# A recommendation kernel's start: loads in fewer, larger arrays on two queues, VectorE's first work in another order, and buffers cleared by engines in place of a copy

**Trace summary.** One profiled execution on the slowest core, in us unless ns is written; L12 is line 12 of the kernel. 1 busy time (PEld: TensorE's weight loads), 2 busy tenths in 40 slices (PEclk: granted clock), 3 DMA queues, 4 the chain that ended last, 5 costly groups with the idle time before them and its releaser, 6 DMA issues. The chain is left out here.

```text
span 276.6 us, 6084 instructions
## 1 busy us (share of the span) xinstructions
PE 238.5 (86%) x2277; PEld 224.7 (81%) x2277; DVE 193.1 (70%) x388; ACT 152.7 (55%) x290; POOL 167.1 (60%) x175
## 2 busy tenths in 40 slices
PE   0887703983699999999999999999999999999986
PEld 0444603982599998999899989999999999999975
DVE  3559899999999239955994699289919982970000
ACT  1377153653465639664766465756656664776303
POOL 4778777778877777777777777777777700000000
PEclk9999785999569999999999999999999999999999
DMA  7898210123210222223312321232213321101200
GB/s 212 231 285 284 63 14 12 14 67 61 61 17 12 64 45 46 61 64 59 73 16 64 66 63 24 56 65 63 36 45 66 61 53 18 41 4 50 42 18 1
DMA packets 23707, 17.97 MB, mean 65 GB/s; under 512 B 7842, under 2 KB 22195, under 8 KB 23436
## 3 DMA queue, kind: packets, MB, share of 16 engines
q1 hardware_dynamic: 17692, 14.85, 20.1%
q0 software_dynamic: 5376, 2.76, 6.8%
q10 hardware_dynamic: 624, 0.16, 0.3%
HBM read 10.01 MB, written 0.00 MB: 36 GB/s over the span
## 5 line engine op out<-in xcount | busy, mean ns | idle before, releaser
L457 POOL DMA_INDIRECT emb<-in_tbl,ids_now x168 | 166.3, 990 | 53.9 <-issue 50.0
L865 PE MATMUL ring<-bd,pairs 128*91 128x108 f32 (+1 forms) x1024 | 99.6, 259 | 13.2 <-DVE bd L570 13.2
L865 PEld LDWEIGHTS ring<-bd,pairs 128*91 128x91 f32 (+1 forms) x1024 | 97.6, 168 | 14.5 <-issue 14.5
L729 ACT ACTIVATE prod<-ring 91x432 f32<-91x432 f32 (+1 forms) x128 | 67.4, 529 | 29.3 <-PE ring L865 29.0
L583 DVE TENSOR_TENSOR pairs<-own,xe 128x896 f32<-128x896 f32 (+1 forms) x64 | 54.1, 912 | 0.4
L879 PE MATMUL z_ps<-prod,vt 128*128 128x128 f32 x416 | 52.3, 286 | 1.9 <-DMA extra_sb<-prod 1.2
L879 PEld LDWEIGHTS z_ps<-prod,vt 128*128 128x128 f32 x416 | 50.2, 201 | 3.9 <-issue 2.2
L729 ACT ACTIVATE bd<-xe 32x416 f32<-32x416 f32 x48 | 46.2, 963 | 10.1 <-DVE xe L560 8.6
L508 DVE TENSOR_SCALAR chosen<-ids_across,row_of 125x640 bf16<-125x640 int32 x64 | 51.0, 869 | 0.0
L516 DVE TENSOR_REDUCE emb<-h_ps 128x160 f32<-128x480 f32 x8 | 5.2, 656 | 38.4 <-PE h_ps L904 29.1
L1027 PE MATMUL ring<-w1s,w2t 128*128 128x365 f32 x52 | 18.9, 519 | 9.5 <-DMA w2t<-in_L_rec_W 8.1
(11 more groups left out here) (65 smaller groups left out, 158.8 us busy)
## 6 DMA issues: line engine op xcount, KB each, us to landing
emb<-in_tbl,ids_now POOLq DMA_INDIRECT x168
ids_across<-in_picked_ids SPq DMA_DIRECT2D x8, 320.0 KB, 3.7
extra_sb<-prod SPq DMA_DIRECT2D x24, 78.0 KB
bd<-bd SPq DMA_DIRECT2D x1, 1728.0 KB, 8.3
prod<-prod SPq DMA_DIRECT2D x8, 175.5 KB
w2t<-in_L_rec_W SPq DMA_DIRECT2D x1, 1216.0 KB, 8.5
cross_sb<-prod SPq DMA_DIRECT2D x72, 6.5 KB
prod<-prod SPq DMA_DIRECT2D x8, 143.0 KB
```

Of the source, the lines that this page charges most:

```text
L457: pool.indirect_dma_start(out=emb[par][:, K * f:K * f + K], out_offset=None, in_=tables[f][:, :], in_offset=bass.IndirectOffsetOnAxis(ap=i ...
L729: return nc.scalar.activation(dst, src, ACT.Copy)
L865: mm = pe.matmul(tile_bank(t, m)[0:ROWS[x], u * NJ * NG:(u + 1) * NJ * NG], pairs[:, s, ROW0[x]:ROW0[x] + ROWS[x]], bd[par][:, s].rearrang ...
```

**Old kernel.**

| what | value |
|---|---|
| median of three runs | 277.87 us |
| the profiled execution | 278.77 us |
| its span in the profile | 276.6 us |
| TensorE matmul busy | 238.5 us (86%) |
| VectorE busy | 193.1 us (70%) |
| GpSimd busy | 167.1 us (60%) |
| ScalarE busy | 152.7 us (55%) |
| HBM read | 10.01 MB, 36 GB/s over the span |

**Reference program.**

```python
e = stack([tbl_f[ids[:, f]] for f in range(26)], axis=1)       # (1024, 26, 32), f32
x1 = einsum('bik,bjk,hij->bhk', e, e, W1) + b1[None, :, None]  # W1 (128, 26, 26)
x2 = einsum('bik,bjk,hij->bhk', x1, e, W2) + b2[None, :, None] # W2 (128, 128, 26)
z = concatenate([x1, x2], axis=1).sum(-1)                      # (1024, 256)
h = concatenate([z, dense_ctx], axis=1)                        # (1024, 272)
h = maximum(h @ W_top1 + b_top1, 0)                            # 512
h = maximum(h @ W_top2 + b_top2, 0)                            # 256
y = h @ W_top3
```

**Modification.** Seven arrays for the upper layers become three, the five small tables become one (padded from 125 to 128 partitions), W1 and b1 become one; ids, W_top1 and W_top2 are laid out per partition on the host. ScalarE's queue takes W1, the small tables, the dense part of W_top1 and the columns of biases; SyncE's takes the rest, in another order. `bd[1]` is no longer copied from `bd[0]` by a DMA: ScalarE clears it and VectorE sets its ones. VectorE clears `bd[0]` ahead of its wait for the ids. In tile 0, ScalarE alone fills `bd` for the second set. `fold_a` and `split_dense_weights` change places, and the picks of tile 0 stand ahead of field 17 of the fills in place of field 23.

```diff
-PICK0_BEFORE = 23
+PICK0_BEFORE = 17
...
-        wt3_sb = sb("wt3_sb", [P, C2])
-        bt1_sb = sb("bt1_sb", [P, C1])
-        bt2_sb = sb("bt2_sb", [P, C2])
-        b2_sb = sb("b2_sb", [P, 1])
+        columns_sb = sb("columns_sb", [P, C1 + C2 + C2 + 1])
         b2k = sb("b2k", [P, 1])
+        zero = sb("zero", [P, 1])
...
-        w1_sb, staged = staged[:, 0:NF * NF], staged[:, NF * NF:]
-        whole = staged[0:CHUNK_ROWS, 0:PICKED * CHUNKS * K].rearrange("p (f c k) -> p f c k", c=CHUNKS, k=K)
+        w1_b1, staged = staged[:, 0:NF * NF + 1], staged[:, NF * NF + 1:]
+        w1_sb, b1_sb = w1_b1[:, 0:NF * NF], w1_b1[:, NF * NF:]
+        tables_sb = staged[:, 0:PICKED * CHUNKS * K]
+        whole = tables_sb[0:CHUNK_ROWS].rearrange("p (f c k) -> p f c k", c=CHUNKS, k=K)
...
-            sp.dma_start(ids_sb[:], ids.rearrange("(t p) f -> p t f", p=P)).then_inc(ids_in, 16)
-            sp.dma_start(w1_sb, w1.rearrange("i p q -> i (p q)")).then_inc(w1_in, 16)
-            with nc.allow_non_contiguous_dma(reason="one value per partition"):
-                sp.dma_start(w1s[:, ONE:ONE + 1], b1.rearrange("(i o) -> i o", o=1)).then_inc(w1_in, 16)
+            def spread_ids(t):
+
+                sp.dma_start(ids_across[:, :, 0:P], picked_ids[t].partition_broadcast(P)).then_inc(across_in, 16)
+
+            sp.dma_start(ids_sb[:].rearrange("p t f -> p (t f)"), ids).then_inc(ids_in, 16)
             for i, (j0, j1) in enumerate(W2_PARTS):
                 sp.dma_start(w2t[:, j0:j1, :], w2[:, j0:j1, :]).then_inc(w2_in[i], 16)
-            for f in range(PICKED):
-                table = tables[FETCHED[0] + f]
-                sp.dma_start(whole[:, f], table.rearrange("(p c) k -> p c k", c=CHUNKS)).then_inc(tables_in, 16)
-
-            def spread_ids(t):
-
-                sp.dma_start(ids_across[:, :, 0:P], picked_ids[t].partition_broadcast(P)).then_inc(across_in, 16)
-
-            spread_ids(0)
+                if i == 0:
+                    spread_ids(0)
             sp.dma_start(dense_sb, dense).then_inc(dense_in, 16)
-            sp.dma_start(wt1d_sb, wt1_dense).then_inc(mlp_in, 16)
-            sp.dma_start(wt1_sb[:], wt1[0:2 * P, :].rearrange("(c p) n -> p c n", p=P)).then_inc(mlp_in, 16)
-            sp.dma_start(wt2_sb[:], wt2.rearrange("(c p) n -> p c n", p=P)).then_inc(mlp_in, 16)
-            with nc.allow_non_contiguous_dma(reason="one value per partition"):
-                sp.dma_start(wt3_sb[:], wt3.rearrange("(c p) o -> p (c o)", p=P)).then_inc(mlp_in, 16)
-                sp.dma_start(bt1_sb[:], bt1.rearrange("(c p) -> p c", p=P)).then_inc(mlp_in, 16)
-                sp.dma_start(bt2_sb[:], bt2.rearrange("(c p) -> p c", p=P)).then_inc(mlp_in, 16)
-                sp.dma_start(b2_sb[:], b2.rearrange("(h o) -> h o", o=1)).then_inc(mlp_in, 16)
-
-            sp.wait_ge(ones_set, NG)
-            sp.dma_start(bd[1][:], bd[0][:]).then_inc(bd_copied, 16)
...
+            nc.vector.memset(zero[:], 0.0).then_inc(zero_ready, 1)
             nc.vector.memset(pairs[:, :, ONE:ONE + 1], 1.0)
+            nc.vector.memset(bd[0][:], 0.0).then_inc(cleared_vec, 1)
+            nc.vector.memset(w1s[:, ONE_A:AW], 0.0)
             dve.wait_ge(ids_in, 16)
             for t in range(2):
                 copy_ids(t, t)
-            def prepare_bd():
-
-                nc.vector.memset(bd[0][:], 0.0).then_inc(cleared_vec, 1)
-                dve.wait_ge(cleared_vec, 1)
+
+            def set_ones(par):
+
                 for g in range(NG):
-                    nc.vector.memset(bd[0][K * g:K * g + K, :, ONE_SLOT, g], 1.0).then_inc(ones_set, 1)
+                    nc.vector.memset(bd[par][K * g:K * g + K, :, ONE_SLOT, g], 1.0).then_inc(ones_set, 1)
+
+            dve.wait_ge(cleared_vec, 1)
+            set_ones(0)
             def split_tables():
-                dve.wait_ge(tables_in, 16 * PICKED)
+                dve.wait_ge(tables_in, 16)
...
-            nc.vector.memset(w1s[:, ONE_A:AW], 0.0)
-            dve.wait_ge(w1_in, 32)
+            dve.wait_ge(w1_in, 16)
+            nc.vector.tensor_copy(w1s[:, ONE:ONE + 1], b1_sb)
...
-            prepare_bd()
+            dve.wait_ge(bd_cleared, 1)
+            set_ones(1)
             dve.wait_ge(rows_counted, 1)
             nc.vector.tensor_copy(row_of[:], row_ids[:]).then_inc(rows_ready, 1)
             split_tables()
...
-                if x == 1:
-
-                    if isinstance(t, int) and t == 0:
-                        dve.wait_ge(bd_copied, 16)
+                first = isinstance(t, int) and t == 0
+                if x == 1 and not first:
+
                     for g in range(BD_BY_SCALAR, NG):
                         last = nc.vector.tensor_copy(bd_part(par, 1, g), own_fields(1)[K * g:K * g + K])
                     last.then_inc(bd_by_vector, 1)
...
-                dve.wait_ge(mlp_in, MLP_LOADS * 16)
+                dve.wait_ge(dense_in, 32)
...
-            split_dense_weights()
+            fold_a()
             add_parts(0, 0)
             form_pairs(0, 0, 0)
-            fold_a()
+            split_dense_weights()
             form_pairs(1, 0, 0)
...
+            act.dma_start(w1_b1, w1).then_inc(w1_in, 16)
+            act.dma_start(tables_sb, small_tables).then_inc(tables_in, 16)
+            act.dma_start(wt1d_sb, wt1_dense).then_inc(dense_in, 16)
+            act.dma_start(columns_sb[:], columns).then_inc(mlp_in, 16)
+            act.wait_ge(zero_ready, 1)
+            copy(bd[1][:].rearrange("p s j g -> p (s j g)"), zero[:].broadcast_to([P, NS * NJ * NG])).then_inc(bd_cleared, 1)
             for j in range(NF):
                 if j == NF // 2:
-                    act.wait_ge(dense_in, 16)
+                    act.wait_ge(dense_in, 32)
...
-            act.wait_ge(bd_copied, 16)
+            act.wait_ge(ones_set, 2 * NG)
             fill_block_diagonal(0, 0, 0)
-            fill_block_diagonal(1, 0, 0, 0, BD_BY_SCALAR)
+            fill_block_diagonal(1, 0, 0)
...
-                        pe.wait_ge(bd_by_vector, t + 1)
+                        if not (isinstance(t, int) and t == 0):
+                            pe.wait_ge(bd_by_vector, t)
...
+    small = np.zeros((P, PICKED, CHUNKS, K), np.float32)
+    for i, f in enumerate(fields[NA - PICKED:NA]):
+        small[:CHUNK_ROWS, i] = np.asarray(inputs[f"tbl_{f}"]).reshape(CHUNK_ROWS, CHUNKS, K)
...
+    columns = dram("columns", np.concatenate([by_rows(np.asarray(inputs[n]).reshape(-1, 1))[:, :, 0] for n in
+                                              ("b_top1", "b_top2", "W_top3", "L0_rec_b2")], 1))
```

More of the change, by code:

```diff
@@ L206, in emptied_s_at, with dlrm_kernel @@
     return fills_before(t) + m + 1
-def dlrm_kernel(nc, dense, ids, picked_ids, tables, wt1, wt1_dense, bt1, wt2, bt2, wt3, w1, b1, w2, b2, out):
+def dlrm_kernel(nc, dense, ids, picked_ids, tables, small_tables, wt1, wt1_dense, wt2, columns, w1, w2, out):
     DD, BATCH = dense.shape
     NT = BATCH // P
-    H1, H2 = wt1.shape[1], wt2.shape[1]
+    H1, H2 = wt1.shape[2], wt2.shape[2]
     C1, C2 = H1 // P, H2 // P
-    MLP_LOADS = 7
+    MLP_LOADS = 3
     assert NT % 2 == 0 and NT >= 4 and NFILL % RING == 0 and DD == P
@@ L255, in dlrm_kernel @@
         h2_sb = sb("h2_sb", [P, C2, P])
+        bt1_sb, bt2_sb = columns_sb[:, 0:C1], columns_sb[:, C1:C1 + C2]
+        wt3_sb, b2_sb = columns_sb[:, C1 + C2:C1 + 2 * C2], columns_sb[:, C1 + 2 * C2:C1 + 2 * C2 + 1]
         v = sb("v", [P, NF * VS])
@@ L294, in dlrm_kernel @@
         picked = sem("picked")
-        bd_copied = sem("bd_copied")
+        zero_ready, bd_cleared = sem("zero_ready"), sem("bd_cleared")
         w1_folded = sem("w1_folded")
@@ L363, in _ @@
         def _(sp):
-            sp.dma_start(ids_sb[:], ids.rearrange("(t p) f -> p t f", p=P)).then_inc(ids_in, 16)
-            sp.dma_start(w1_sb, w1.rearrange("i p q -> i (p q)")).then_inc(w1_in, 16)
-            with nc.allow_non_contiguous_dma(reason="one value per partition"):
-                sp.dma_start(w1s[:, ONE:ONE + 1], b1.rearrange("(i o) -> i o", o=1)).then_inc(w1_in, 16)
+            def spread_ids(t):
+                sp.dma_start(ids_across[:, :, 0:P], picked_ids[t].partition_broadcast(P)).then_inc(across_in, 16)
+            sp.dma_start(ids_sb[:].rearrange("p t f -> p (t f)"), ids).then_inc(ids_in, 16)
             for i, (j0, j1) in enumerate(W2_PARTS):
                 sp.dma_start(w2t[:, j0:j1, :], w2[:, j0:j1, :]).then_inc(w2_in[i], 16)
-            for f in range(PICKED):
-                table = tables[FETCHED[0] + f]
-                sp.dma_start(whole[:, f], table.rearrange("(p c) k -> p c k", c=CHUNKS)).then_inc(tables_in, 16)
-            def spread_ids(t):
-                sp.dma_start(ids_across[:, :, 0:P], picked_ids[t].partition_broadcast(P)).then_inc(across_in, 16)
-            spread_ids(0)
-            sp.dma_start(dense_sb, dense).then_inc(dense_in, 16)
-            sp.dma_start(wt1d_sb, wt1_dense).then_inc(mlp_in, 16)
```

(38 more changed lines are left out.)

**Predicted.** VectorE was taken to bound the kernel until V's packing ends at 71.0 us; an earlier split (7 us), copies left out (1.80) and the exchange (minus 0.3) gave 8.5 us together, predicting 269.3 us, range 266 to 273.5.

**After the run.** The edit saved 3.4% of the run time.

The changed kernel takes 269.03 us (median of 10 runs, 266.69 to 269.78), beside 278.11 us for the kernel before (10 runs, 276.06 to 281.35): 9.08 us less. The ratio of the mean times is 0.9655, 95% interval 0.961 to 0.9699, which is 9.6 us of 278; one slow run of the kernel before, of 281.35 us, is left out of it. The ratios of the experiments are formed in the same way.

A forecast was written before the change was run, and what follows sets the result against it.

The forecast's parts named there:

- The start of the split: VectorE's split of the small tables: starts at about 10 instead of 17, tables landing near 9; gain 7 us.
- The 1.80 us of copies: VectorE leaves tile 0's two block-diagonal copies to ScalarE, which has idle time; gain 1.80 us.
- The exchange of the fold and the dense weights: V fold (2.84 us) and dense weights, in the shadow of the picks, change places on VectorE: about even, minus 0.3.
- The gathers: Gathers at 1.25 us each start half a microsecond later and end just ahead of need.
- The sum of 8.5 us: Earlier split, two copies left out and the exchange, together 8.5 us gained on VectorE before V's packing ends.
- TensorE's products: TensorE's products start about 6 us earlier but end before V's packing, so the packing still decides.
- the other side: TensorE's fills come late, holding VectorE 7 us or more; ends at 278 us; slower by over 2% given 0.02.
- The clock: Slow clock behind TensorE's stall for V's packing: a shorter stall may save part of it; counted as nothing.

**Why the prediction was right.**

**The main cause: the small tables reach VectorE 10 us earlier, and VectorE's unbroken chain carries that to the end.** The forecast said that VectorE limits the kernel until V is packed, that it had waited for the tables, and that what it wins there reaches the end. Before, it waited 4.88 us for them, until 17.01 us; after, they are in at 6.7 us and VectorE begins with them at 8.99 us. V's packing ends 9.05 us earlier and the median fell by 9.08 us. With the tables' load alone moved to the last place of SyncE's queue, the changed kernel took 276.23 us beside 279.05 of the kernel before, and 7.83 us of the 9.05 at the packing were given back. The place in the queue alone is not all of it: the kernel before, with its table loads moved ahead of W2 and the picks earlier, took 275.68 us. There the tables were in at 12.5 us only, VectorE was busy until 12.26, and W2 came late. What brings the tables in by 6.7 us, the second queue or the one larger array, is not shown; both came with the change.

**The start of the split: right, a little low.** The forecast had tables near 9 us, VectorE free at 9 to 10, and a gain of 7 us. The tables came at 6.7 us and VectorE was free at 8.99, so VectorE's own queue decided and not the load; the one-hot rows start 7.97 us earlier. The tables' landing time was mis-sized by 2.3 us, and it did not matter, since the load was no longer the last to come. What made the gain 1 us too low was VectorE's own work ahead of the split, put at 10 us in the sum.

**The 1.80 us of copies: right.** Leaving two block-diagonal copies of tile 0 to ScalarE was to win their 1.80 us. From the transposes of tile 0's second set to the next one-hot rows VectorE took 7.39 us before and 5.43 after, 1.96 less. With the two copies alone back on VectorE, TensorE's first products started 0.73 us earlier and the packing still ended 2.67 us later, 2.0 us of it behind the gathers: VectorE's chain decides when the packing ends, not TensorE's start. In time the two kernels cannot be told apart with certainty (271.37 us beside 269.03, with intervals of the ratios that overlap).

**The exchange of the fold and the dense weights: about even, as said.** It was put at minus 0.3 us. Behind the one-hot rows VectorE now had 2.86 us of folding in place of 3.13 of dense weights, and in the next stretch 3.25 us of dense weights in place of 2.75 of folding: minus 0.23. Another 0.45 us was won between the end of that work and the first transposes: a pause of 0.51 us ahead of them is gone. The forecast did not have it, and no run tells what ended it. The picks ran at the full clock after the change (1.86 us for 40 matmuls, and 3.36 before, for the most part at the half clock), but they also started later behind the one-hot rows (7.72 us after those began, and 6.52 before), so that VectorE's wait for them stayed as it was (0.49 and 0.46).

**The gathers: the step that missed.** The forecast had GpSimd's gathers start half a microsecond later and end just ahead of need, at no cost. They cost 1.14 us. The first one started 1.04 us later, and the reason is the load of the ids, which took 3.7 us to land and not 2.7. These are the first gather before, the same after, and the landing times of the ids before and after (last column):

```profile
4.55 1.10 POOL L457 DMA_INDIRECT emb<-in_tbl,ids_now  x1 [2.98 <-DVE ids_now L474]
...
5.59 1.10 POOL L445 DMA_INDIRECT emb<-in_tbl,ids_now  x1 [4.02 <-DVE ids_now L462]
```

```profile
ids_sb<-in_ids SPq DMA_DIRECT2D x1, 104.0 KB, 2.7
...
ids_sb<-in_ids SPq DMA_DIRECT2D x1, 104.0 KB, 3.7
```

VectorE's clear of the first buffer, which now stands ahead of its copy of the ids, is not the reason: with the clear moved behind W1's sums VectorE waited for the ids until 4.45, and the first gather started at 5.55. The last gather of tile 0 started 0.77 us later than before, at 32.61, which is near the forecast. The larger part of the miss is on VectorE's side. By the forecast's own terms it would have come to the gathers 6.7 us earlier than before, at 35.5; it came at 34.04 and waited until 35.18. So the wait took back most of what the earlier split and the shorter stretch behind the picks had won beyond the forecast. It is also what is left to win on this path: as long as the gathers end where they do, whatever makes VectorE earlier is lost at it.

The sum of 8.5 us is 0.55 under the 9.05 at the packing: the start of the one-hot rows was 0.97 too low, the copies 0.16, the exchange 0.07, and 0.49 came from stretches that the forecast did not have, against 1.14 for the gathers. The terms of VectorE's chain, from the two traces:

| stretch of VectorE's chain | before | after | gain |
|---|---|---|---|
| to the start of the one-hot rows | 22.53 | 14.56 | 7.97 |
| to the first set's transposes | 11.09 | 10.37 | 0.72 |
| to the second set's transposes | 8.61 | 10.25 | -1.64 (1.14 of it the gather wait) |
| to the next one-hot rows | 7.39 | 5.43 | 1.96 |
| to the last packing copies | 20.98 | 20.94 | 0.04 |
| sum | 70.60 | 61.55 | 9.05 |

**TensorE's products and the other side: right.** TensorE's products were to start about 6 us earlier and still end before the packing: 45.72 before, 40.07 after, and TensorE waits 2.29 us for the packing. The feared way to lose it all, TensorE's fills of V coming late, did not happen: they started at 8.42 us and not 8.12. It does happen when the tables stand ahead of W2 on the one old queue: the fills then started at 13.78 us, and that kernel won 2.9 us only.

**The clock: left out of the sum, and it was nil between the two profiles,** 8.70 us before (the row below) and 8.60 after for the 52 interaction matmuls behind the stall.

```profile
74.74 8.70 PE L879 MATMUL z_ps<-prod,vt 128*128 128x128 f32 x52 [0.64 <-ACT vt L729]
```

It is not nil as such: with VectorE's clear moved behind W1's sums the packing ended 1.95 us later, and the kernel took 269.43 us, within the noise of 269.03, and in its trace the same 52 matmuls ran in 6.07 us. What the clear's place is worth in time is therefore open; in the chain it is 1.95 us.

**What to carry to other kernels.**

Find the engine whose chain is unbroken up to the point where the steady part begins, and look at what it first waits for: a load that is small beside the others can be the first in need, and here its early arrival carried 7.83 of the 9.05 us. When such a wait is removed, price the next supplier of that engine at its new start time, here the gathers, since their slack shrinks by the whole gain. And measure a change of this size by where the chain ends in the trace, because the clock behind a stall hid 2.5 us here.

**What was not expected of the hardware.**

**One program gets different shares of the half clock.** Of the 12 executions of the changed kernel on record, the four with a mean granted clock of 0.974 had spans of 264.5 to 265.2 us and the five with 0.962 had 267.0 to 267.8, 2 to 3 us more; the other three, at 0.967 and 0.968, had 266.9 to 267.8. At what time the clock rose in each is not known, since only one of them has a trace. Two kernels can be compared by their traces: ahead of the fall to the half clock (1.2 GHz) TensorE had stood idle for the packing in both, and the rise to 2.4 GHz came during busy matmuls, but in the window 70 to 72 us in one kernel and 66 to 68 in another whose stall ended only 2 us later (64.00 against 62.04). The Trainium skill (TensorE: Matmul & The Clock Gate, Part 1) says that the window in which activity is watched runs free of the kernel's start, so that the moment of transition varies; the traces agree as far as they show the moment moving between two kernels, and the 12 executions as far as their mean clock differs.

**GpSimd's gather instructions can be slow while VectorE splits the tables or folds V.** The timeline of GpSimd in the changed kernel during the split (8.99 to 14.6 us), beside 0.94 us as a rule:

```profile
9.51 1.16 POOL L445 DMA_INDIRECT emb<-in_tbl,ids_now  x1 [0.30 <-issue]
...
10.98 1.39 POOL L445 DMA_INDIRECT emb<-in_tbl,ids_now  x1 [0.30 <-issue]
...
12.68 2.09 POOL L445 DMA_INDIRECT emb<-in_tbl,ids_now  x1 [0.30 <-issue]
...
15.07 0.95 POOL L445 DMA_INDIRECT emb<-in_tbl,ids_now  x1 [0.30 <-issue]
```

Before, the longer ones (1.41, 1.38 and 2.08 us) began at 17.25, 18.96 and 20.65, inside the split from 17.01 to 22.6; with the tables last they began at 18.34, 19.80 and 21.50, inside the split from 17.74. They move with the split in every kernel. In the changed kernel all beside the one-hot rows, from 14.56 to 20.9, took 0.94 or 0.95 us, and one beside the fold of V took 3.94 us, at 53.93. Two of the three longer ones of the split end just behind one of VectorE's casts to bf16: in the changed kernel at 12.37 and 14.77, where the casts end at 12.26 and 14.64, and in the kernel before at 20.34 and 22.73, behind casts that end at 20.23 and 22.62. The Trainium skill (SBUF — State Buffer, Terms) says that VectorE and GpSimd share a pair of SBUF ports that one of them holds for a whole instruction while the other is blocked; the traces agree in time, but no run here took the one away from the other to prove it, and the one-hot rows show that not all of VectorE's work does it.
